# Second group's weights in six transfers by parts, V's first pieces projected sooner, two shares on GpSimd

## The chip, the cores and the metric

The kernel runs on one core of a Trainium2 chip. The metric is the device time of one execution in microseconds. The engines are called by the names of the profile: PE (TensorE) for matmuls and transposes, DVE (VectorE), ACT (ScalarE), POOL (GpSimd), and SP, whose queue issues nearly all transfers.

## What is computed

One transformer layer on x of (4, 256, 256), in float32. A bidirectional WKV scan of a side input conditions x; its result goes through causal attention with 16 heads of 128; a second scan conditions the sum, and a mixture of eight experts (top two) follows. Cut to what matters:

```python
def attention(x, W_K, W_Q, W_V, W_O):
    k = einsum('ihd,bpd->biph', W_K, x); q = einsum('ihd,bpd->biph', W_Q, x); v = einsum('ihd,bpd->biph', W_V, x)
    scores = einsum('biph,biqh->biqp', k, q)            # causal mask, then softmax(scores / sqrt(d_head))
    z = einsum('biqp,biph->biqh', softmax(masked), v)
    return einsum('df,bqf->bqd', W_O, z_flat)
x = x + attention(wkv(x, f, f, w, u, cond), W_K, W_Q, W_V, W_O)
x = x + experts(wkv(x, f, f, w2, u2, cond), gate_w, expert_w, expert_b)
```

## The kernel before

Each engine has one list of instructions, written out by hand, and takes it in order; semaphores join the lists. The attention is cut into 16 blocks, each a group of four heads (0 to 3) and one of four batches, and a block into four units, one head each: 64 units, u = 0 to 63. The first block is (group 0, batch 0), the second (group 1, batch 0).

Every product is made in three passes over a high and a low part of each operand. So each tile that PE reads is split first: ACT copies it to the high part, and DVE (from PSUM) or POOL (from SBUF) subtracts that copy for the low part. For a unit u:

- `project_qk(u)` on PE, then `qk_high(u)` on ACT (L646) and `qk_low(u)` on DVE (L895);
- `scores(u)` on PE, `maxima(u)` on DVE (L882 to L886), `exps(u)` on ACT (L658, in two parts), `reciprocals(u)` on DVE (L891);
- the shares: the first third of the row on ACT (L665), the other two thirds on ACT (L667) for the units in `SHARES_ACT` and on POOL (L433) for the others;
- `turn(u)` on PE, three transposes (L1163), `pT_high(u)` on ACT (L673), `pT_low(u)` on DVE (L904);
- `values(u)` on PE (L1179 to L1182), `z_high(u)` on ACT (L680), `z_low(u)` on DVE (L909), `z_last(u)` on POOL (L439).

Each block also needs V in two pieces: `project_v(i, t)` on PE into the single bank psV, `v_high(i, t)` on ACT (L652), `v_low(i, t)` on DVE (L899). `values(u)` waits for both pieces of its block and for `pT_low(u)`.

The weights of one group, 2 MB, come into one tile `raw` with the slots Q, K, V and O: Q and K in one transfer of 1 MB (`load_qk`), V and O in one of 512 KB each. A group is then split in eight parts by `refill`, four for Q and K (one head each), two for V, two for O: a copy on ACT (L519) and a subtraction on POOL (L398), 128 x 512 numbers each. A slot of `raw` is loaded again when POOL has done all of its parts. The loads stand in the list of SP, so a load that waits holds those behind it.

```python
        def load_qk(g):
            if g:
                sp.wait_ge(wlo_qk, g * GH)
            sp.dma_start(raw[:, SLOT_Q:SLOT_K + 1], ap["weights"][g, :, SLOT_Q:SLOT_K + 1]).then_inc(raw_qk, 16)
```

Where in the lists of ACT and POOL a refill stands is set by the tables `REFILL_ACT` and `REFILL_POOL`: kind, group, part, unit, and the place in the unit. The place "M" is behind `exps(u)` on ACT and ahead of the shares on POOL, "E" is at the unit's end. The pieces of the scans (`COND_DVE_AT`, `COND_ACT_AT`, `COND_POOL_AT`) are placed in the same way. PE's list is written out call by call up to unit 8, and by a loop from unit 9. Before unit 0 the first scan is computed, and the refills of group 0 are made (Q, K and V, six parts, then O).

Of the kernel before, what the change touches and what calls it, by code (L numbers as in the profile page):

```python
# [26 lines left out]
P = 128  # L27
B, T, C = 4, 256, 256
TD = 64
H, DH = 16, 128  # L30
# [41 lines left out]
COND_POOL_AT = {  # L72
# [10 lines left out]
REFILL_ACT = (  # L83
    ("qk", 1, 0, 0, "E"),
    ("qk", 1, 1, 0, "E"),
    ("v", 1, 0, 1, "M"),
    ("qk", 1, 2, 1, "E"),
    ("v", 1, 1, 1, "M"),
    ("qk", 1, 3, 3, "E"),
    ("o", 1, 0, 9, "M"),  # L90
# [26 lines left out]
REFILL_POOL = (  # L117
    ("o", 0, 0, 2, "E"),
    ("o", 0, 1, 6, "E"),
    ("qk", 1, 0, 0, "M"),  # L120
    ("qk", 1, 1, 0, "M"),
    ("v", 1, 0, 0, "M"),
    ("qk", 1, 2, 3, "M"),
    ("v", 1, 1, 3, "M"),
    ("qk", 1, 3, 3, "E"),
    ("o", 1, 0, 9, "M"),
# [40 lines left out]
def build(nc, ctx, ap):  # L167
# [3 lines left out]
    def sem(name):  # L171
        return ctx.enter_context(nc.semaphore(name))
# [86 lines left out]
    in_f0, in_f1, in_f23, in_x0, in_x1, in_x23 = (sem(f"in_{n}") for n in ("f0", "f1", "f23", "x0", "x1", "x23"))  # L259
    raw_v, raw_qk, raw_o = sem("raw_v"), sem("raw_qk"), sem("raw_o")  # L260
    consts, const_step, ones_set, tsummed = sem("consts"), sem("const_step"), sem("ones_set"), sem("tsummed")
    pre_dve, pre_act, rested = sem("pre_dve"), sem("pre_act"), sem("rested")
# [63 lines left out]
    def _(sp):  # L326
# [16 lines left out]
        def load_f(lo, hi, landed):  # L343
            sp.dma_start(fT[:, lo:hi], ap["fT"][:, lo:hi]).then_inc(landed, 16)
# [12 lines left out]
        load_x(1, 2, in_x1)  # L357
        load_qk(1)
        load_v(1)
        load_f(2, 4, in_f23)  # L360
        load_o(1)
        load_x(2, 4, in_x23)
        sp.dma_start(gate_w[:], ap["gate_w"]).then_inc(in_late, 16)
# [148 lines left out]
    def _(act):  # L512
        def refill(kind, g, part):
            landed, hi = {"v": (raw_v, whi_v), "qk": (raw_qk, whi_qk), "o": (raw_o, whi_o)}[kind]
            act.wait_ge(landed, g * 16 + 16)
            if g > 1:
                freed, per_block = {"v": (v_done, TT), "qk": (qk_done, GH), "o": (o_done, CB)}[kind]
                act.wait_ge(freed, per_block * (LAST_BLOCK[g - 2] + 1))
            act.activation(w_view(w_hi[:, g % 2], kind, part), w_view(raw, kind, part), ACT.Copy).then_inc(hi, 1)  # L519
# [193 lines left out]
        first_y_high(1)  # L713
        for part in range(2):
            refill("o", 0, part)
        qk_high(0)
        qk_high(1)
        do(-1, "E")
        for u in range(UNITS):
            i, h = u // GH, u % GH  # L720
            if u >= 2:
                pT_high(u - 2)
            exps(u)
            if 1 <= h <= TT and i > 0:
                v_high(i, h - 1)
            do(u, "M")
            if u + 2 < UNITS:
                qk_high(u + 2)
            if 1 <= h <= TT and i == 0:
                v_high(i, h - 1)  # L730
            if u >= 3:
                z_high(u - 3)
            shares(u)
            do(u, "E")
        pT_high(62)
# [19 lines left out]
    def _(dve):  # L755
# [264 lines left out]
        for u in range(UNITS):  # L1020
            maxima(u)
            if u >= 2:
                pT_low(u - 2)
            do(u, "M")
            reciprocals(u)
            do(u, "V")
            i, h = u // GH, u % GH
            if 1 <= h <= TT and i > 0:
                v_low(i, h - 1)
            if u + 2 < UNITS:  # L1030
                qk_low(u + 2)
            if 1 <= h <= TT and i == 0:
                v_low(i, h - 1)
            if u >= 3:
                z_low(u - 3)
            do(u, "E")
# [52 lines left out]
    def _(pe):  # L1089
# [192 lines left out]
        scores(0)  # L1282
        project_qk(2)
        turn(0)
        scores(1)
        project_qk(3)
        project_v(0, 0)
        project_qk(4)
        scores(2)
        project_v(0, 1)  # L1290
        scores(3)
        turn(1)
# [142 lines left out]
def lay_out(inputs):  # L1435
# [47 lines left out]
```

## Time and profile before

| | |
|---|---|
| Median of 3 runs | 359.25 us (359.11 to 359.72) |
| The profiled execution | 359.07 us |
| Its span in the profile | 357.2 us |
| Busy: PE, DVE, ACT, POOL | 95%, 86%, 70%, 63% |
| Mean granted clock of PE | 0.995 |
| DMA | 14.14 MB, 40 GB/s over the span |

The profile shows one execution. Busy time is a share of the span; the start of an instruction is counted from the span's start. Where an engine sat idle before an instruction, the timeline gives the time and what ended it. Instructions that follow each other overlap a little, so the step from one start to the next is shorter than an instruction's own time. PE's clock is given as a share of full speed.

### The profile page before, as it was taken

To read this page: it belongs to the slowest core of one execution; us is meant where nothing else is said; L and a number is where in the kernel's file an instruction comes from. 1 tells how busy PE (TensorE), PEld (TensorE's weight loads), DVE (VectorE), ACT (ScalarE), POOL (GpSimd) and SP (SyncE) were. 2 spreads that over 40 slices of the span, in tenths; PEclk is the share of its full clock that TensorE was granted. 3 is DMA by queue.
4 is the path that set the end of the run, shared out by engine and by line. 5 is a ranking of instruction groups with operands and counts; after the bars stand their busy time and mean duration, and the time that the engine had idled before them with its cause. 6 is when DMAs were issued, how large, how long until landed. Compare 5 with 4: busy or idle time off the path is not lost.

```text
span 357.2 us, 7425 instructions
## 1 busy us (share of the span) xinstructions
PE 339.4 (95%) x2396; PEld 316.5 (89%) x2396; DVE 308.4 (86%) x888; ACT 251.7 (70%) x685; POOL 223.5 (63%) x237
## 2 busy tenths in 40 slices
PE   0877999999999999999999999999999999999996
PEld 0766989999999999999999999999999989888885
DVE  4987998999999899999998999898756796879865
ACT  5879887989788969887968897888857856321000
POOL 5967887865856597978957996685863635121000
PEclk9999899999999999999999999999999999999999
DMA  4570008100000000013100013100000000000000
GB/s 149 204 237 3 0 2 290 55 15 2 2 0 3 1 2 2 0 61 118 38 22 3 2 50 130 60 2 0 3 2 1 2 0 3 0 0 31 30 31 29
DMA packets 4549, 14.14 MB, mean 40 GB/s; under 512 B 776, under 2 KB 1824, under 8 KB 3872
## 3 DMA queue, kind: packets, MB, share of 16 engines
q1 hardware_dynamic: 4368, 13.67, 11.4%
q8 instruction: 20, 0.33, 0.4%
q14 instruction: 17, 0.14, 0.1%
q10 hardware_dynamic: 144, 0.01, 0.0%
HBM read 12.61 MB, written 1.05 MB: 38 GB/s over the span
## 4 chain that ended last, share of the span: by engine, by line
PE 86%; DVE 8%; ACT 3%; issue 1%; DMA 1%; POOL 0%; DVEq 0%; POOLq 0%
PE psQK L1093 10%; PE psQK L1095 10%; PE psQK L1094 10%; PE psT L1163 6%; PE psS L1093 5%; PE psO L1093 5%; PE psO L1094 4%; PE psO L1095 4%; PE psV L1093 4%; PE psZ L1179 4%; PE psV L1094 4%; PE psV L1095 4%; PE psS L1095 4%; PE psS L1094 4%; PE psS L1148 2%; PE psZ L1181 2%
## 5 line engine op out<-in xcount | busy, mean ns | idle before, releaser
L433 POOL TENSOR_SCALAR prob<-prob,rsum 128x256 f32<-128x256 f32 x60 | 59.7, 995 | 45.2 <-DVE rsum L891 44.9
L658 ACT ACTIVATE prob<-prob,ntop 128x256 f32<-128x256 f32 (+1 forms) x128 | 57.2, 449 | 33.7 <-DVE ntop L883 33.4
L1093 PE MATMUL psQK<-y_hi,w_hi 128*128 128x256 f32 x256 | 73.4, 287 | 0.9 <-DVE y_lo L813 0.9
L1095 PE MATMUL psQK<-y_hi,w_lo 128*128 128x256 f32 x256 | 72.7, 284 | 0.0
L1094 PE MATMUL psQK<-y_lo,w_hi 128*128 128x256 f32 x256 | 72.6, 284 | 0.0
L439 POOL TENSOR_TENSOR z_lo<-z_lo,z_two 128x256 fp32r<-128x256 f32 x64 | 48.9, 763 | 26.0 <-DVE z_lo L909 25.9
L398 POOL TENSOR_TENSOR w_lo<-raw,w_hi 128x512 fp32r<-128x512 f32 x40 | 52.3, 1324 | 5.5 <-ACT w_hi L519 5.4
L1093 PEld LDWEIGHTS psQK<-y_hi,w_hi 128*128 128x128 f32 x256 | 49.1, 192 | 2.7 <-POOL w_lo L398 0.8
L1094 PEld LDWEIGHTS psQK<-y_lo,w_hi 128*128 128x128 f32 x256 | 49.2, 192 | 1.1
L895 DVE TENSOR_TENSOR qk<-psQK,qk 128x512 fp32r<-128x512 f32 x64 | 43.6, 682 | 7.1 <-ACT qk L646 6.6
L1095 PEld LDWEIGHTS psQK<-y_hi,w_lo 128*128 128x128 f32 x256 | 49.1, 192 | 0.0
L646 ACT ACTIVATE qk<-psQK 128x512 fp32r<-128x512 f32 x64 | 37.4, 584 | 6.5 <-PE psQK L1095 6.0
L680 ACT ACTIVATE z_two<-psZ 128x512 fp32r<-128x512 f32 x64 | 37.7, 590 | 4.3 <-PE psZ L1182 4.3
L904 DVE TENSOR_TENSOR pT<-psT,pT 128x384 fp32r<-128x384 f32 x64 | 35.4, 553 | 4.8 <-ACT pT L673 4.5
L1093 PE MATMUL psO<-z_two,w_hi 128*128 128x256 f32 x128 | 37.6, 294 | 0.0
L1095 PE MATMUL psO<-z_two,w_lo 128*128 128x256 f32 x128 | 36.2, 283 | 0.0
L1094 PE MATMUL psO<-z_lo,w_hi 128*128 128x256 f32 x128 | 36.2, 283 | 0.0
L673 ACT ACTIVATE pT<-psT 128x384 fp32r<-128x384 f32 x64 | 30.8, 481 | 5.3 <-PE psT L1163 5.1
L1163 PE MATMUL psT<-identf,prob 128*128 128x128 f32 x192 | 32.4, 278 | 1.8 <-ACT prob L667 1.7
L665 ACT ACTIVATE prob<-prob,rsum 128x128 f32<-128x128 f32 x64 | 25.4, 397 | 4.1 <-DVE rsum L891 4.1
L1179 PE MATMUL psZ<-pT,v_hi 128*128 128x512 f32 x64 | 25.4, 397 | 2.5 <-issue 2.4
L1093 PE MATMUL psV<-w_hi,y_hi 128*128 128x512 f32 (+1 forms) x66 | 26.3, 399 | 0.5 <-DVE v_lo L899 0.5
(172 smaller groups left out, 1042.5 us busy)
## 6 DMA issues: line engine op xcount, KB each, us to landing
raw<-in_weights SPq DMA_DIRECT2D x5, 1024.0 KB, 6.4
raw<-in_weights SPq DMA_DIRECT2D x10, 512.0 KB, 4.2
out<-fT SPq DMA_DIRECT2D x8, 128.0 KB, 1.7
fT<-in_fT SPq DMA_DIRECT2D x2, 256.0 KB, 5.5
xT<-in_xT SPq DMA_DIRECT2D x2, 256.0 KB, 6.7
fT<-in_fT SPq DMA_DIRECT2D x1, 512.0 KB, 5.5
xT<-in_xT SPq DMA_DIRECT2D x1, 512.0 KB, 5.3
expert_b<-in_expert_b SPq DMA_DIRECT2D x2, 8.0 KB
```

What stands on the lines that cost most here:

```text
L398: pool.tensor_tensor(w_view(w_lo[:, g % 2], kind, part), w_view(raw, kind, part), w_view(w_hi[:, g % 2], kind, part).bitcast(F32), ALU.sub ...
L433: pool.tensor_scalar(prob[:, k, P:3 * P], prob[:, k, P:3 * P], rsum[:, k, 1:2], None, ALU.mult).then_inc(shared, 1)
L439: pool.tensor_tensor(z_lo[:, i % 2, h], z_lo[:, i % 2, h].bitcast(F32), z_two[:, i % 2, h, 1].bitcast(F32), ALU.add).then_inc(z_ready, 1)
L646: act.activation(qk_hi[:, u % 2], psQK[u % 2][:], ACT.Copy).then_inc(qk_hi_done, 1)
L658: ins = act.activation(prob[:, k, lo:hi], prob[:, k, lo:hi], ACT.Exp, scale=-1.0, bias=ntop[:, k, q:q + 1], accum_out=ssum[:, k, q:q + 1])
L680: act.activation(z_two[:, i % 2, h], halves(psZ), ACT.Copy).then_inc(z_hi_done, 1)
L895: dve.tensor_tensor(qk_lo[:, u % 2], psQK[u % 2][:], qk_hi[:, u % 2].bitcast(F32), ALU.subtract).then_inc(qk_ready, 1)
L1093: pe.matmul(out, ah, bh, start=first and k == 0, stop=False)
L1094: pe.matmul(out, ah, bl, start=False, stop=False)
L1095: ins = pe.matmul(out, al, bh, start=False, stop=last and k == n - 1)
L1163: ins = pe.transpose(psT[:, n * P:(n + 1) * P], prob[:, u % 2, c * P:(c + 1) * P], identf[:])
L1179: pe.matmul(psZ[:], v_hi[:, i % 2, 0, heads], pT[:, k, :, P:3 * P], start=True, stop=False)
```

## The change

The 1 MB transfer of Q and K of group 1 becomes four of 256 KB, one for each head, each waiting only for its own part of group 0; V's 512 KB becomes two of 256 KB. Each has a semaphore of its own. For that the host lays Q and K out by head, and `raw` is read by head. On SP's list xT's last load moves ahead of `load_o(1)`. On ACT's list the refills of group 1 move: two Q and K parts take the place of the two O parts ahead of `qk_high(0)`, the other two and V's first part stand behind `qk_high(1)`, ahead of `exps(0)`; the O parts of group 0 go to units 4 and 5. On POOL's list the four Q and K parts of group 1 stand together in unit 0, V's parts behind them, the O parts of group 0 both in unit 6. On PE's list `project_v(0, 0)` moves ahead of `turn(0)` and `project_v(0, 1)` ahead of `project_qk(4)`; `v_high` and `v_low` of block 0 come earlier on ACT and DVE. The second share of units 2 and 3 moves from ACT to POOL.

```diff
@@ COND_POOL_AT
-    1: (("clamp", 0, "M"), ("den", 0, "E"), ("eukv", 2, "E"), ("num", 2, "E"), ("y_low", 5, "M")),
+    1: (("clamp", 0, "M"), ("den", 0, "E"), ("eukv", 2, "M"), ("num", 2, "E"), ("y_low", 5, "M")),
@@ REFILL_ACT = (
-    ("qk", 1, 0, 0, "E"),
-    ("qk", 1, 1, 0, "E"),
-    ("v", 1, 0, 1, "M"),
-    ("qk", 1, 2, 1, "E"),
     ("v", 1, 1, 1, "M"),
-    ("qk", 1, 3, 3, "E"),
+    ("o", 0, 0, 4, "E"),
+    ("o", 0, 1, 5, "E"),
     ("o", 1, 0, 9, "M"),
@@ REFILL_POOL = (
-    ("o", 0, 0, 2, "E"),
-    ("o", 0, 1, 6, "E"),
     ("qk", 1, 0, 0, "M"),
     ("qk", 1, 1, 0, "M"),
-    ("v", 1, 0, 0, "M"),
-    ("qk", 1, 2, 3, "M"),
-    ("v", 1, 1, 3, "M"),
-    ("qk", 1, 3, 3, "E"),
+    ("qk", 1, 2, 0, "M"),
+    ("qk", 1, 3, 0, "M"),
+    ("v", 1, 0, 0, "E"),
+    ("v", 1, 1, 1, "M"),
+    ("o", 0, 0, 6, "M"),
+    ("o", 0, 1, 6, "E"),
@@
-SHARES_ACT = (0, 1, 2, 3)
+SHARES_ACT = (0, 1)
@@ build
+    raw_qk_second = [sem(f"raw_qk_second{h}") for h in range(GH)]
+    raw_v_second = [sem(f"raw_v_second{c}") for c in range(CB)]
...
+    raw_by_head = raw[:, SLOT_Q:SLOT_K + 1].rearrange("p s c n -> p (s c n)").rearrange(
+        "p (h s c n) -> p h s c n", h=GH, s=2, c=CB)
+
     def w_view(t, kind, part):
+        if kind == "qk" and t is raw:
+            return raw_by_head[:, part]
@@ SP
-        load_qk(1)
-        load_v(1)
+        for h in range(GH):
+            sp.wait_ge(wlo_qk, h + 1)
+            sp.dma_start(raw_by_head[:, h], ap["weights"][1, :, SLOT_Q:SLOT_K + 1].rearrange("p s c n -> p (s c n)").rearrange(
+                "p (h n) -> p h n", h=GH)[:, h].rearrange("p (s c n) -> p s c n", s=2, c=CB)).then_inc(raw_qk_second[h], 16)
+        for c in range(CB):
+            sp.wait_ge(wlo_v, c + 1)
+            sp.dma_start(raw[:, SLOT_V, c], ap["weights"][1, :, SLOT_V, c]).then_inc(raw_v_second[c], 16)
         load_f(2, 4, in_f23)
+        load_x(2, 4, in_x23)
         load_o(1)
-        load_x(2, 4, in_x23)
@@ ACT, refill
-            act.wait_ge(landed, g * 16 + 16)
+            if g == 1 and kind == "qk":
+                act.wait_ge(raw_qk_second[part], 16)
+            elif g == 1 and kind == "v":
+                act.wait_ge(raw_v_second[part], 16)
+            else:
+                act.wait_ge(landed, 16 * g if g > 1 and kind != "o" else 16 * g + 16)
@@ ACT, its list
-        for part in range(2):
-            refill("o", 0, part)
+        for h in range(2):
+            refill("qk", 1, h)
         qk_high(0)
         qk_high(1)
+        for h in range(2, GH):
+            refill("qk", 1, h)
+        refill("v", 1, 0)
...
-            if 1 <= h <= TT and i == 0:
-                v_high(i, h - 1)
             if u >= 3:
                 z_high(u - 3)
             shares(u)
+            if u < TT:
+                v_high(0, u)
@@ DVE, its list
             maxima(u)
+            if 1 <= u <= TT:
+                v_low(0, u - 1)
...
-            if 1 <= h <= TT and i == 0:
-                v_low(i, h - 1)
@@ PE, its list
         project_qk(2)
+        project_v(0, 0)
         turn(0)
         scores(1)
         project_qk(3)
-        project_v(0, 0)
-        project_qk(4)
         scores(2)
         project_v(0, 1)
+        project_qk(4)
         scores(3)
@@ lay_out
+    by_head = weights[:, :, SLOT_Q:SLOT_K + 1].reshape(GROUPS + 1, P, 2, CB, GH, DH).transpose(0, 1, 4, 2, 3, 5)
+    weights[:, :, SLOT_Q:SLOT_K + 1] = np.ascontiguousarray(by_head).reshape(GROUPS + 1, P, 2, CB, GH * DH)
```

The tables say little of what stands next to what, so the lists themselves follow at three places. The line numbers of the changed kernel differ (L533 is the copy of a refill, L660 `qk_high`, L672 `exps`, L666 `v_high`, L679 and L681 the shares, L687 `pT_high`; on POOL L407 is a refill, L426 and L430 are `den` and `eukv` of the second scan, L435 `num`, L442 the share).

ACT, from `first_y_high(1)` to `exps(0)`, before:

```order
L709 ACTIVATE y_hi<-psO 128x256
L519 ACTIVATE w_hi<-raw 128x512 x2
L646 ACTIVATE qk<-psQK 128x512 x2
L658 ACTIVATE prob,ssum<-prob,ntop 128x256
L658 ACTIVATE prob,ssum<-prob,ntop 128x128
```

and now:

```order
L723 ACTIVATE y_hi<-psO 128x256
L533 ACTIVATE w_hi<-raw 128x4x128 x2
L660 ACTIVATE qk<-psQK 128x512 x2
L533 ACTIVATE w_hi<-raw 128x4x128 x2
L533 ACTIVATE w_hi<-raw 128x512
L672 ACTIVATE prob,ssum<-prob,ntop 128x256
L672 ACTIVATE prob,ssum<-prob,ntop 128x128
```

Two copies of Q and K parts stand where those of O were, and two more and one of V have come ahead of `exps(0)`.

ACT, from `exps(1)` to the first part of `exps(2)`, before:

```order
L658 ACTIVATE prob,ssum<-prob,ntop 128x256
L658 ACTIVATE prob,ssum<-prob,ntop 128x128
L519 ACTIVATE w_hi<-raw 128x512 x2
L646 ACTIVATE qk<-psQK 128x512
L652 ACTIVATE v_hi<-psV 128x512
L665 ACTIVATE prob<-prob,rsum 128x128
L667 ACTIVATE prob<-prob,rsum 128x256
L519 ACTIVATE w_hi<-raw 128x4x128
L673 ACTIVATE pT<-psT 128x384
L658 ACTIVATE prob,ssum<-prob,ntop 128x256
```

and now:

```order
L672 ACTIVATE prob,ssum<-prob,ntop 128x256
L672 ACTIVATE prob,ssum<-prob,ntop 128x128
L533 ACTIVATE w_hi<-raw 128x512
L660 ACTIVATE qk<-psQK 128x512
L679 ACTIVATE prob<-prob,rsum 128x128
L681 ACTIVATE prob<-prob,rsum 128x256
L666 ACTIVATE v_hi<-psV 128x512
L687 ACTIVATE pT<-psT 128x384
L672 ACTIVATE prob,ssum<-prob,ntop 128x256
```

Of three weight copies one is left, and the copy of V's piece (now the second, before the first) stands behind the shares.

POOL, from `clamp` of the second scan on, before:

```order
L412 TENSOR_SCALAR tiles<-tiles 128x512
L398 TENSOR_TENSOR w_lo<-raw,w_hi 128x4x128 x2
L398 TENSOR_TENSOR w_lo<-raw,w_hi 128x512
L417 TENSOR_TENSOR tiles<-tiles 128x512
L421 TENSOR_TENSOR tiles<-tiles,fT 128x512
L426 TENSOR_TENSOR tiles<-tiles 128x512
L398 TENSOR_TENSOR w_lo<-raw,w_hi 128x512
L398 TENSOR_TENSOR w_lo<-raw,w_hi 128x4x128
L398 TENSOR_TENSOR w_lo<-raw,w_hi 128x512
L408 TENSOR_TENSOR tiles<-tiles,fT 128x512
```

and now:

```order
L421 TENSOR_SCALAR tiles<-tiles 128x512
L407 TENSOR_TENSOR w_lo<-raw,w_hi 128x4x128 x4
L426 TENSOR_TENSOR tiles<-tiles 128x512
L407 TENSOR_TENSOR w_lo<-raw,w_hi 128x512 x2
L430 TENSOR_TENSOR tiles<-tiles,fT 128x512
L442 TENSOR_SCALAR prob<-prob,rsum 128x256
L435 TENSOR_TENSOR tiles<-tiles 128x512
L442 TENSOR_SCALAR prob<-prob,rsum 128x256
L417 TENSOR_TENSOR tiles<-tiles,fT 128x512
```

All six parts of group 1 now stand ahead of `eukv`, and the shares of units 2 and 3 (L442) have come in around `num`.

## Rows read from the trace of the kernel before

**Rows 1.** Windows: stretch, length, busy us (and instructions) by engine, PEclk, DMA share, GB/s.
```profile
36.00:40.00 4.00, 4.00 (x23) 4.00 (x22) 4.00 (x8) 4.00 (x13) 2.57 (x3) 0.57 0.00 0
36.00:48.00 12.00, 11.32 (x73) 10.45 (x72) 12.00 (x29) 10.83 (x31) 9.01 (x10) 0.86 0.00 0
52.00:340.00 288.00, 287.55 (x2098) 270.86 (x2097) 255.06 (x764) 209.97 (x579) 183.40 (x183) 1.00 0.09 29
```
**Rows 2.** Timeline of PE: start us, us, instruction, [idle before, releaser].
```profile
24.07 0.41 PE L1163 MATMUL psT<-identf,prob 128*128 128x128 f32 x2 [1.68 <-ACT prob L667]
26.46 0.40 PE L1093 MATMUL psV<-w_hi,y_hi 128*128 128x512 f32 x1
...
27.84 0.28 PE L1093 MATMUL psQK<-y_hi,w_hi 128*128 128x256 f32 x1
...
34.78 0.47 PE L1179 MATMUL psZ<-pT,v_hi 128*128 128x512 f32 x1 [2.38 <-issue]
...
47.63 0.47 PE L1093 MATMUL psV<-w_hi,y_hi 128*128 128x512 f32 x1 [0.54 <-DVE v_lo L899]
...
55.72 0.36 PE L1093 MATMUL psO<-z_two,w_hi 128*128 128x256 f32 x1
```
**Rows 3.** Timeline of DVE, 35.7 to 47.3 us.
```profile
35.77 0.56 DVE L904 TENSOR_TENSOR pT<-psT,pT 128x384 fp32r<-128x384 f32 x1 [0.34 <-ACT pT L673]
...
46.82 0.67 DVE L899 TENSOR_TENSOR v_lo<-psV,v_hi 128x512 fp32r<-128x512 f32 x1
```
**Rows 4.** Timeline of ACT, 18.6 to 34.2 us.
```profile
18.66 1.31 ACT L646 ACTIVATE qk<-psQK 128x512 fp32r<-128x512 f32 x2 [0.49 <-PE psQK L1095]
...
21.66 0.51 ACT L658 ACTIVATE prob<-prob,ntop 128x256 f32<-128x256 f32 x1 [1.69 <-DVE ntop L883]
...
25.88 0.51 ACT L658 ACTIVATE prob<-prob,ntop 128x256 f32<-128x256 f32 x1 [0.20 <-DVE ntop L883]
...
26.78 1.14 ACT L519 ACTIVATE w_hi<-raw 128x512 fp32r<-128x512 f32 x2
27.82 0.57 ACT L646 ACTIVATE qk<-psQK 128x512 fp32r<-128x512 f32 x1
...
30.80 0.51 ACT L658 ACTIVATE prob<-prob,ntop 128x256 f32<-128x256 f32 x1 [0.34 <-DVE ntop L883]
...
32.98 0.58 ACT L652 ACTIVATE v_hi<-psV 128x512 fp32r<-128x512 f32 x1
33.45 0.39 ACT L665 ACTIVATE prob<-prob,rsum 128x128 f32<-128x128 f32 x1
33.74 0.50 ACT L667 ACTIVATE prob<-prob,rsum 128x256 f32<-128x256 f32 x1
```
**Rows 5.** Timeline of POOL, the six refills of group 0, and the sixth.
```profile
12.10 7.66 POOL L398 TENSOR_TENSOR w_lo<-raw,w_hi 128x512 fp32r<-128x512 f32 x6
...
18.29 1.47 POOL L398 TENSOR_TENSOR w_lo<-raw,w_hi 128x512 fp32r<-128x512 f32 x1
```
**Rows 6.** Timeline of the SP queue: issue us, us.
```profile
0.72 0.39 SPq L344 DMA_DIRECT2D fT<-in_fT  x1
...
19.79 0.33 SPq L336 DMA_DIRECT2D raw<-in_weights  x1
```
**Rows 7.** Tile queries, issue to landing: fT issued at 0.72; raw at 19.79; fT at 5.20.
```profile
DMA to landing us min/median/max: 3.1/3.1/3.1
...
DMA to landing us min/median/max: 4.5/4.5/4.5
...
DMA to landing us min/median/max: 7.8/7.8/7.8
```
**Rows 8.** The page, part 6: DMA issues, KB each, median us from issue to landing.
```profile
out<-fT SPq DMA_DIRECT2D x8, 128.0 KB, 1.7
```
**Rows 9.** Timeline of POOL, 51 to 54 us.
```profile
51.20 0.93 POOL L433 TENSOR_SCALAR prob<-prob,rsum 128x256 f32<-128x256 f32 x1
52.10 1.30 POOL L398 TENSOR_TENSOR w_lo<-raw,w_hi 128x512 fp32r<-128x512 f32 x1
```

## The prediction, made before the changed kernel had run

> **What bounds the kernel now.** I read the busy shares first (TensorE is busy in 95% of the span, as the table above has it), then the windows, to see where the other 5% lie. From 52 to 340 us TensorE is busy in 287.55 of 288.00 us [rows 1]: there nothing but its own work sets the pace, and whatever shift it enters with, it leaves with. The change touches only what stands ahead of that. So the question is one number: how much earlier does TensorE enter the gapless part?
>
> The timeline of TensorE shows its waits there [rows 2]: 1.68 us ahead of `turn(0)` at 24.07 (for ScalarE's share), 2.38 us ahead of `values(0)` at 34.78, and 0.54 us ahead of `project_v(1, 1)` at 47.63, for VectorE's `v_low(1, 0)`. The last is the one that counts. From 36 to 48 us VectorE is busy in 12.00 of 12.00 us, while TensorE spends 36 to 40 at a granted clock of 0.57 (of its two levels, 1.2 and 2.4 GHz, mostly the lower, after the 2.38 us wait) and is idle for 12.00 - 11.32 = 0.68 us all the same [rows 1]. VectorE works one unbroken list there, from `pT_low(1)` at 35.77 to `v_low(1, 0)` at 46.82 [rows 3]; none of its instructions is changed. Its first one waited 0.34 us for ScalarE's `pT_high(1)`. So the path into the gapless part is ScalarE until 35.8, then VectorE until 47.5, then TensorE. A microsecond saved on TensorE in the middle is worth nothing by itself; one saved on ScalarE ahead of `pT_high(1)` is worth a microsecond at the end.
>
> **The change, part by part.**
>
> *V's pieces earlier, TensorE.* A V piece is 27.84 - 26.46 = 1.38 us of matmuls [rows 2]. The first now runs in the 1.68 us wait ahead of `turn(0)`: cost 0. If that wait were gone it would cost its 1.38 us. The 2.38 us wait ahead of `values(0)` goes, since both `v_low` are done before `pT_low(0)`. Gain on TensorE up to 3.8 us, at the end 0 by itself: TensorE only comes sooner to where it waits for VectorE.
>
> *ScalarE between `exps(1)` and `pT_high(1)`.* This is the term that counts.
> - From `exps(1)` at 25.88 to `exps(2)` at 30.80 it has three weight copies of group 1 in 4.92 us; one (V's second part) stays. Two at 0.52 go (two take 27.82 - 26.78 = 1.04 [rows 4]): -1.04. `v_high(0, 0)` leaves and `v_high(0, 1)` comes: 0.
> - The 0.34 us that it idled ahead of `exps(2)` goes too: `scores(2)` no longer stands behind a V piece and `project_qk(4)`. -0.34.
> - From `exps(2)` to `pT_high(1)`, `v_high(0, 1)` has left (33.45 - 32.98 = 0.47) and the second share of unit 2 is now on GpSimd (0.50 busy, of which 0.10 overlaps the next one, as with the copies: 0.40 [rows 4]). -0.87.
>
> Together -2.25 us, if `exps(1)` starts where it did.
>
> *The six transfers, and the copy ahead of `exps(0)`.* It does not start there. ScalarE takes its queue in order, and `refill("v", 1, 0)` now stands ahead of `exps(0)`, which began at 21.66 [rows 4]. Its transfer waits for GpSimd's fifth `w_lo` of group 0, done when the sixth starts, at 18.29 [rows 5]. SP issued 0.03 us behind the sixth's end at 19.76 [rows 5, 6]; I take the issue at 18.34. The time to landing of 256 KB at that moment is not in the trace. From below: 128 KB stores landed in 1.7 us [rows 8], so it might be there by 20.1, and anything up to 21.14 (21.66 less a copy of 0.52) delays nothing. From above: the 512 KB V load with company took 4.5 us [rows 7], which is 22.84 and a delay of 1.70. The nearest row is the first load of fT, 256 KB in the same 2 KB rows with nothing beside it: 3.1 us [rows 7]; I take it, and 0.1 us for the start behind it. Landed 21.5, copied from 21.6, `exps(0)` at 22.1: a delay of 0.45 us, which passes through `turn(0)`, `scores(1)` and `exps(1)` one to one.
>
> Here the Trainium skill speaks against the change: the page "DMA: Bandwidth & Descriptors", section "Measured (HBM→SBUF, 128 partitions, SWDGE, issued from GpSimd)", wants transfers batched to 1 MiB or more. By its section "Anatomy of one DMA — SWDGE (gpsimd) path", with some 2.0 us fixed and bytes at 436 GB/s, a part would land (an estimate from that page) 2.6 us after its issue, with no delay and a time of 357.0. The measured 3.1 us goes into my sum instead.
>
> The head parts have more room. The second part's `w_lo` ends at 12.10 + 2 x 1.24 = 14.6 (five of the six take 7.66 - 1.47 = 6.19 us [rows 5]); landed at 17.75, copied by 18.4, ahead of `qk_high(0)` at 18.66 [rows 4]. Cover 0.3 us; at 4.5 us to landing it would push `qk_high(0)` by about 1.1 us, less than the V part's own 1.70, and the two do not add. Cost 0.
>
> *GpSimd.* It gets two shares, some 0.93 us each [rows 9], and its copies of group 1 move together into unit 0. Units 2 and 3's shares are read by `turn(2)` and `turn(3)`. TensorE has slack there: it waits again for VectorE in any case. I cost them at 0; the cover is that slack, and without it `turn(2)` would be late by what GpSimd's list of nine instructions is late. The two O pieces now both stand in unit 6: one more `w_lo` of 1.30 us ahead of its share and the last one. `output(0, 0)` began at 55.72 [rows 2] and the last O piece was ready at 53.40 [rows 9]: 2.3 us of room, 1.0 left. Cost 0. For the same reason SP's `load_o(1)` is issued no later than before, relative to TensorE; xT's last load is now ahead of it and can only come sooner: 0.
>
> **Sum.** -2.25 + 0.45 = -1.80 us at `pT_low(1)`; VectorE's list is unchanged, so -1.80 at 47.63 and at the end. The profiled execution took 359.07 us (span 357.2 and 1.9 around it), so 357.27; it stands 0.18 below the median of 359.25. Against the median: **357.45 us**.
>
> **Rivals.**
> - *Larger: both waits and the slow clock are given back whole.* 1.68 + 2.38 us, and the 0.43 x 4.00 = 1.72 us that the clock of 0.57 took: 5.8 us, 353.5. For it: the waits and the clock are in the rows. Against: VectorE's 12.00 of 12.00 [rows 1] would have to shrink. The Trainium skill ("TensorE: Matmul & The Clock Gate", "Part 1: The HAM clock gate (the "warmup" mystery)") has TensorE fall to half its clock after idling and makes removing the idle time worth that much; the trace agrees on the fall and not on its worth here. Chance 0.05.
> - *No change: the slow clock moves to where TensorE sets the end.* TensorE still idles between 30 and 46 us, in other pieces. If the clock is granted low once it has entered the gapless part, it costs the same 1.72 us and leaves 0.1: 359.2. Against it: from 40 to 48 us the clock was whole again, (12 x 0.86 - 4 x 0.57) / 8 = 1.0 [rows 1], though TensorE still waited there. Chance 0.12.
> - *No change: the start of VectorE's list is held by something else*, such as GpSimd's `den(1)`, behind four copies now, or by a ScalarE wait that my subtraction misses. It takes 1.1 us or more of it; about 358.9. Chance 0.06.
> - *Slower: V's first part lands late.* The copy blocks ScalarE's queue, hence `exps(0)`, everything behind it and TensorE. The time is 357.0 plus the landing's delay beyond 21.14 us: even at 23.4 (5.1 us after issue), slower by over 0.2% from 24.1 (5.8 us). The row for it: the 256 KB load of fT at 5.20, behind three loads of 1.8 MB together, took 7.8 us [rows 7]; that gives 26.1 and a time of 362.0. Against it: only a 256 KB part issued 1.2 us earlier is ahead of it now. Chance 0.10.
>
> **How the numbers follow.** My forecast has 0.67: a gain between 0.55 (4.5 us to landing, 358.7) and 2.25 (no delay, 357.0). A measurement of this kernel can tell about 0.2%, 0.72 us, from no change; so faster takes the forecast and the larger rival, 0.72, same the two in the middle, 0.18, slower 0.10. The range goes from 356.7 (no delay, and 0.3 for the spread of the runs) to 359.3 (the clock case); 0.15 lies outside.
>
> **What would show it.** Right: `exps(0)` starts at about 22.1 behind a V copy that waited for its transfer; the wait ahead of `turn(0)` is about 0.8; none is left ahead of `values(0)`; `exps(2)` at 29.9, `pT_low(1)` at 34.0; VectorE without a gap from there; `project_v(1, 1)` at 45.8, again behind `v_low(1, 0)`; TensorE gapless after that, `output(0, 0)` at 53.9 without a wait. Wrong: `project_v(1, 1)` earlier than 44 (VectorE did not bound), a granted clock under 0.9 after 46 us, a wait for `w_lo` ahead of `output(0, 0)`, or ScalarE idle before a weight copy by more than 1.5 us.

## The result and the profile after

The change makes the kernel slower: 360.21 us in the median of 15 runs (359.82 to 361.13) against 359.18 (359.05 to 360.07) in 15 runs of the kernel before, a ratio of 1.0031 with a 95% interval of 1.0022 to 1.0040. The runs of the changed kernel lie in two heaps, eight from 359.82 to 360.21 and seven from 361.06 to 361.13. The profiled execution, 361.09 us with a span of 359.3, is one of the upper heap; it stands 2.02 us above the profiled 359.07 of before. The median of 360.21 is the highest run of the lower heap; against the upper heap, differences are some 0.9 us larger than against this median.

Windows of the profile after, with the columns of [rows 1]:

```profile
24.00:28.00 4.00, 3.13 (x25) 2.96 (x25) 4.00 (x5) 1.46 (x4) 4.00 (x4) 1.00 0.29 100
...
36.00:40.00 4.00, 2.77 (x20) 2.41 (x20) 4.00 (x11) 2.71 (x9) 3.04 (x3) 1.00 0.00 2
36.00:48.00 12.00, 8.57 (x58) 7.37 (x59) 12.00 (x33) 9.23 (x27) 6.65 (x7) 1.00 0.00 1
60.00:340.00 280.00, 279.46 (x2037) 262.95 (x2037) 247.92 (x746) 205.79 (x566) 179.63 (x179) 1.00 0.08 25
```

The frame of the prediction holds. From 60 to 340 us TensorE is still gapless, and from 36 to 48 us VectorE is still busy in 12.00 of 12.00 us. The granted clock is whole from 36 to 40 us, where it was 0.57 [rows 1]; what TensorE gained by that it spent waiting, 12.00 - 8.57 = 3.43 us idle instead of 0.68. So again what counts first is the moment at which TensorE enters the gapless part. The odd row is the first: from 24 to 28 us VectorE was busy all the time, and with five instructions.

Timeline of TensorE after, the rows that answer [rows 2]:

```profile
24.43 0.52 PE L1180 MATMUL psT<-identf,prob 128*128 128x128 f32 x3 [0.59 <-ACT prob L681]
...
33.08 0.48 PE L1196 MATMUL psZ<-pT,v_hi 128*128 128x512 f32 x1
...
49.24 0.47 PE L1110 MATMUL psV<-w_hi,y_hi 128*128 128x512 f32 x1 [0.54 <-DVE v_lo L916]
...
57.50 0.36 PE L1110 MATMUL psO<-z_two,w_hi 128*128 128x256 f32 x1
```

`turn(0)` waited 0.59 us instead of 1.68, `values(0)` not at all and ran 1.70 us sooner. But `project_v(1, 1)` began at 49.24 instead of 47.63, behind the same `v_low(1, 0)`. Between the two lies most of what was lost: 1.61 us of the 2.02. The other 0.4 came behind that point and is taken up under "The account".

Timeline of ScalarE after: the copy of V's first part, `exps(0)` and `exps(1)`.

```profile
21.60 0.63 ACT L533 ACTIVATE w_hi<-raw 128x512 fp32r<-128x512 f32 x1 [0.54 <-DMA raw<-in_weights]
22.14 0.49 ACT L672 ACTIVATE prob<-prob,ntop 128x256 f32<-128x256 f32 x1
28.13 0.51 ACT L672 ACTIVATE prob<-prob,ntop 128x256 f32<-128x256 f32 x1 [2.67 <-DVE ntop L900]
```

V's part was there at 21.6 and `exps(0)` started at 22.14, as forecast. `exps(1)`, forecast at 25.88 + 0.45 = 26.33, came at 28.13, for want of VectorE's maxima. What VectorE did instead stands in its timeline, the two scans of the recurrence in each direction (after):

```profile
24.23 3.34 DVE L791 TENSOR_TENSOR_SCAN tiles<-decay,tiles 128x256 f32<-128x256 f32 x2
...
28.84 0.67 DVE L794 TENSOR_TENSOR_SCAN tiles<-decay,psO 128x256 f32<-128x256 f32 x1
29.43 0.66 DVE L794 TENSOR_TENSOR_SCAN tiles<-decay,psZ 128x256 f32<-128x256 f32 x1
...
33.14 2.99 DVE L794 TENSOR_TENSOR_SCAN tiles<-decay,tiles 128x256 f32<-128x256 f32 x2 [0.23 <-ACT tiles L536]
```

and the same scans before:

```profile
23.77 1.26 DVE L774 TENSOR_TENSOR_SCAN tiles<-decay,tiles 128x256 f32<-128x256 f32 x2
...
25.98 0.68 DVE L777 TENSOR_TENSOR_SCAN tiles<-decay,psO 128x256 f32<-128x256 f32 x1
26.58 0.66 DVE L777 TENSOR_TENSOR_SCAN tiles<-decay,psZ 128x256 f32<-128x256 f32 x1
...
32.23 1.27 DVE L777 TENSOR_TENSOR_SCAN tiles<-decay,tiles 128x256 f32<-128x256 f32 x2 [0.23 <-ACT tiles L522]
```

Two pairs of scans, unchanged in the code, take 3.34 and 2.99 us instead of 1.26 and 1.27: 3.80 us more. With the forecast's -1.80 that makes +2.00, and +2.02 was measured. (That the two agree so well is in part luck, as the account below shows.) The two scans between them, whose second input comes from PSUM, take 0.67 us either way. What differs for the pairs is GpSimd's timeline, before:

```profile
25.25 3.83 POOL L398 TENSOR_TENSOR w_lo<-raw,w_hi 128x512 fp32r<-128x512 f32 x3 [2.67 <-ACT w_hi L519]
29.02 1.30 POOL L417 TENSOR_TENSOR tiles<-tiles 128x512 f32<-128x512 f32 x1
30.27 1.30 POOL L421 TENSOR_TENSOR tiles<-tiles,fT 128x512 f32<-128x512 f32 x1
33.58 1.27 POOL L426 TENSOR_TENSOR tiles<-tiles 128x512 f32<-128x512 f32 x1 [2.01 <-DVE tiles L777]
```

and after:

```profile
22.72 5.92 POOL L407 TENSOR_TENSOR w_lo<-raw,w_hi 128x512 fp32r<-128x512 f32 x4
30.16 1.30 POOL L426 TENSOR_TENSOR tiles<-tiles 128x512 f32<-128x512 f32 x1 [1.52 <-DVE tiles L794]
31.43 2.53 POOL L407 TENSOR_TENSOR w_lo<-raw,w_hi 128x512 fp32r<-128x512 f32 x2
33.92 1.67 POOL L430 TENSOR_TENSOR tiles<-tiles,fT 128x512 f32<-128x512 f32 x1
```

Before, both pairs (23.77 to 25.03 and 32.23 to 33.50) fell wholly into stretches in which GpSimd was idle, 2.67 and 2.01 us long. Now the four copies for Q and K fill the first, and V's copies with `eukv` the second. The scans from PSUM ran beside GpSimd's copies before (25.98 and 26.58, in its stretch from 25.25) and took no longer for it. GpSimd pays as well: four copies take 5.92 us where three took 3.83, which for four would be 5.1, and `eukv` 1.67 instead of 1.30.

So the theory to test (**A**): a VectorE instruction with both inputs in SBUF and a GpSimd instruction with two inputs hinder each other; the price is all of the 3.80 us, and the forecast -1.80 is there underneath. Two rivals, named as in the expectations below: the scans are slowed by the transfers of those microseconds (**B**), or the late V part in ScalarE's list holds everything up and is the whole loss (**C**).

### The profile page after: what moved, and what is told of

It is laid out like the page before. It is cut to its first block, busy times and chain, and to the rows that moved or that the text cites. A ratio compares the mean times of both kernels' runs of the same rounds, so it can differ in the third digit from the quotient of the medians.

```text
span 359.3 us, 7429 instructions
## 1 busy us (share of the span) xinstructions
PE 339.6 (95%) x2396; PEld 315.2 (88%) x2396; DVE 313.2 (87%) x888; ACT 251.2 (70%) x683; POOL 227.7 (63%) x239
## 3 DMA queue, kind: packets, MB, share of 16 engines
HBM read 12.61 MB, written 1.05 MB: 38 GB/s over the span
## 4 chain that ended last, share of the span: by engine, by line
PE 84%; DVE 8%; POOL 3%; DMA 2%; ACT 2%; issue 1%; DVEq 0%; POOLq 0%
PE psQK L1110 9%; PE psQK L1112 9%; PE psQK L1111 9%; PE psT L1180 6%; PE psO L1110 5%; PE psS L1110 5%; PE psO L1111 4%; PE psO L1112 4%; PE psV L1110 4%; PE psZ L1196 4%; PE psV L1111 4%; PE psV L1112 4%; PE psS L1112 4%; PE psS L1111 4%; PE psZ L1198 2%; PE psZ L1197 2%
## 5 line engine op out<-in xcount | busy, mean ns | idle before, releaser
L442 POOL TENSOR_SCALAR prob<-prob,rsum 128x256 f32<-128x256 f32 x62 | 62.2, 1003 | 45.6 <-DVE rsum L908 45.3
L672 ACT ACTIVATE prob<-prob,ntop 128x256 f32<-128x256 f32 (+1 forms) x128 | 57.2, 448 | 34.9 <-DVE ntop L900 34.6
L407 POOL TENSOR_TENSOR w_lo<-raw,w_hi 128x512 fp32r<-128x512 f32 x40 | 53.2, 1345 | 2.8 <-ACT w_hi L533 2.5
L660 ACT ACTIVATE qk<-psQK 128x512 fp32r<-128x512 f32 x64 | 37.5, 586 | 6.1 <-PE psQK L1112 5.7
L687 ACT ACTIVATE pT<-psT 128x384 fp32r<-128x384 f32 x64 | 30.8, 481 | 5.2 <-PE psT L1180 5.1
L679 ACT ACTIVATE prob<-prob,rsum 128x128 f32<-128x128 f32 x64 | 25.4, 397 | 5.1 <-DVE rsum L908 5.0
```

Of the source, the lines that this page charges most:

```text
L407: pool.tensor_tensor(w_view(w_lo[:, g % 2], kind, part), w_view(raw, kind, part), w_view(w_hi[:, g % 2], kind, part).bitcast(F32), ALU.sub ...
L442: pool.tensor_scalar(prob[:, k, P:3 * P], prob[:, k, P:3 * P], rsum[:, k, 1:2], None, ALU.mult).then_inc(shared, 1)
L660: act.activation(qk_hi[:, u % 2], psQK[u % 2][:], ACT.Copy).then_inc(qk_hi_done, 1)
L672: ins = act.activation(prob[:, k, lo:hi], prob[:, k, lo:hi], ACT.Exp, scale=-1.0, bias=ntop[:, k, q:q + 1], accum_out=ssum[:, k, q:q + 1])
```

## The experiments

Lines differ by a few from kernel to kernel, since each edit adds some. Durations of the scans are from the profiled execution of that run.

**GpSimd kept off both pairs.** The changed kernel, with two waits in GpSimd's list and three copies set later:

```diff
 REFILL_POOL = (
     ("qk", 1, 0, 0, "M"),
+    ("scans", 1, 5, 0, "M"),
     ("qk", 1, 1, 0, "M"),
     ("qk", 1, 2, 0, "M"),
-    ("qk", 1, 3, 0, "M"),
-    ("v", 1, 0, 0, "E"),
-    ("v", 1, 1, 1, "M"),
+    ("v", 1, 0, 1, "M"),
+    ("scans", 1, 9, 1, "E"),
+    ("v", 1, 1, 2, "E"),
+    ("qk", 1, 3, 3, "E"),
...
+        def behind_scans(count):
+            pool.wait_ge(c_dve[1], count)
```

> The changed kernel, but GpSimd waits with its copies until VectorE's scans of the second scan step that read and write SBUF are done (the two at 24.2 us and the two at 33.1 us). Theory A (those scans and GpSimd's two-operand work slow each other down: 3.34 and 2.99 us for pairs that took 1.26 before): both pairs are back at 1.26 to 1.3 us, project_v(1, 1) moves from 49.24 to about 45.8, and the time is my forecast's, 357.3 to 357.8 us. Theory B (the scans were slowed by the transfers that land in SBUF at the time, f and x for batches 2 and 3 and the parts of V): the first pair stays above 3 us, and the time stays within 0.7 us of the changed kernel's 360.2. Theory C (the late V part in ScalarE's queue is the whole loss): nothing moves, 360.2.

It takes 357.49 us (ratio 0.9950, 0.9936 to 0.9964): 2.7 us less than the change as made, faster than both kernels, and within 0.04 us of the forecast. Its rows for the pairs, and for the entry of TensorE:

```profile
23.89 1.47 DVE L799 TENSOR_TENSOR_SCAN tiles<-decay,tiles 128x256 f32<-128x256 f32 x2
...
31.02 1.27 DVE L802 TENSOR_TENSOR_SCAN tiles<-decay,tiles 128x256 f32<-128x256 f32 x2 [0.23 <-ACT tiles L544]
```
```profile
45.55 0.47 PE L1118 MATMUL psV<-w_hi,y_hi 128*128 128x512 f32 x1 [0.53 <-DVE v_lo L924]
```

The forecast had 45.8 for that last row. The first pair is not quite free, 1.47 us instead of 1.26: GpSimd's first copy stands ahead of the wait and ran until 24.22. That the time meets the forecast to 0.04 us is partly luck: `exps(0)` came at 21.78, with 0.12 us of delay instead of the 0.45 in the sum, and some 0.4 us were lost behind `project_v(1, 1)` (see the account).

**One pair at a time.** The changed kernel with GpSimd off the first pair alone,

```diff
     ("qk", 1, 0, 0, "M"),
+    ("scans", 1, 5, 0, "M"),
     ("qk", 1, 1, 0, "M"),
```

> The changed kernel, with GpSimd kept off the first pair of SBUF scans only (its second copy of group 1 waits for them); V's two copies then fall on the second pair. Theory A with both pairs on the path: first pair 1.3 to 1.5 us, second about 3.0, so 357.5 plus 1.7 us, 358.9 to 359.4 us. If the second pair is hidden (its delay covered by another wait): 357.4 to 357.8 us.

and off the second alone:

```diff
-    ("v", 1, 0, 0, "E"),
-    ("v", 1, 1, 1, "M"),
+    ("scans", 1, 9, 0, "E"),
+    ("v", 1, 0, 2, "E"),
+    ("v", 1, 1, 3, "E"),
```

> The changed kernel, with GpSimd kept off the second pair only (V's copies, eukv and the shares stand behind those scans). Theory A: first pair 2.5 to 3.3 us, second 1.27, so 357.5 plus 1.2 to 2.1 us, 358.7 to 359.6 us. If only the second pair were on the path: 357.5 us.

The first takes 358.87 us (0.9988, 0.9979 to 0.9997), pairs of 1.26 and 2.80; the second 359.43 (1.0005, 0.9996 to 1.0014), in the profiled run of 358.44 pairs of 2.36 and 1.27. That run is one of the two fastest of eleven (358.35 and 358.44, the others 359.38 to 359.81), so its trace shows the lower heap of this kernel. Each pair carries its own part of the loss.

**The collision alone, in the kernel before.** Two more GpSimd instructions of 128x512 in the gap of 2.67 us; what they compute is read by nobody. Once with two inputs:

```diff
+        def beside_scans():
+            for k in range(2):
+                pool.tensor_tensor(num2[:, k], cols(fT, 0), cols(fT, 1), ALU.subtract)
+
+        at(0, "M", beside_scans)
```

> The kernel before, with two GpSimd tensor_tensor subtractions of 128 x 512 (two operands from SBUF, results nobody reads) in the gap of its list from 22.6 to 25.2 us, where the scans at 23.77 run. Theory A: the pair of scans takes 3 to 3.4 us instead of 1.26, exps(1) starts about 1.9 us later, the time is 360.8 to 361.3 us. Theories B and C: the scans stay at 1.26 and the time at 359.2, since no transfer and no ScalarE work is added.

and once with one:

```diff
+                pool.tensor_scalar(num2[:, k], cols(fT, 0), 1.0, None, ALU.mult)
```

> As e4_two_inputs, with tensor_scalar (one operand from SBUF) in place of tensor_tensor. If it is the second operand that collides, the scans stay near 1.26 us (as at 50.09 us in the kernel before, beside a tensor_scalar) and the time at 359.2; if any GpSimd work does it, the scans take 3 us and the time is 361.

With two inputs the pair takes 2.51 us instead of 1.26, and the time is 359.73 (1.0014, 1.0004 to 1.0024). Nothing of the change is in this kernel, so neither its transfers nor the late V part nor the new lists are needed to lengthen the scans: rivals B and C fall as accounts of them. (B fell in the first experiment too, which left the transfers of that time in place.) Both forecasts were too high, 3 to 3.4 us for the pair and 360.8 to 361.3 for the time. `exps(1)` came 1.06 us late, at 26.94, but `project_v(1, 1)` only 0.60 (48.23), presumably since part of it fell on time in which ScalarE and TensorE had waited anyway. With one input the pair takes 1.67, neither the 1.26 nor the 3 us that the two cases had, and the time, 359.20 (1.0002, 0.9993 to 1.0012), can't be told from before. Its second scan, and the GpSimd instruction beside it:

```profile
24.43 1.07 DVE L780 TENSOR_TENSOR_SCAN tiles<-decay,tiles 128x256 f32<-128x256 f32 x1
```
```profile
24.34 1.49 POOL L463 TENSOR_SCALAR num<-fT 128x512 f32<-128x512 f32 x1
```

**V's first part out of the way.** The changed kernel with ScalarE's copy of that part behind unit 0 instead of ahead of `exps(0)`:

```diff
 REFILL_ACT = (
+    ("v", 1, 0, 0, "E"),
     ("v", 1, 1, 1, "M"),
...
         for h in range(2, GH):
             refill("qk", 1, h)
-        refill("v", 1, 0)
```

> The changed kernel with the copy of V's first part (group 1) behind unit 0 instead of ahead of exps(0) on ScalarE. Theory A: exps(0) at 21.66 instead of 22.14, 0.48 us sooner; the scans still fall beside GpSimd's copies and stay above 3 us; 359.5 to 359.9 us, a gain of some 0.5. Theory C: the whole loss goes, 357 to 358 us.

359.93 us (1.0018, 1.0008 to 1.0027). `exps(0)` is back at 21.73, the pairs take 2.52 and 2.99. Rival C wanted 357 to 358. The forecast by A had both pairs above 3 us; the first one fell as in the lower heap. The same edit on top of the first experiment:

> e1_apart with the copy of V's first part (group 1) behind unit 0 on ScalarE. If the transfer of that part still holds exps(0) back (0.48 us in the changed kernel), 0.1 to 0.5 us under e1_apart, 357.0 to 357.4 us; e1_apart's trace has exps(0) at 21.78, only 0.1 late, so near the upper end.

357.47 us (0.9946, 0.9933 to 0.9960), no gain over 357.49, where 0.1 to 0.5 was expected. In the changed kernel the V part can cost more than its delay, as it also shifts the scans against GpSimd's copies: its removal is worth 1.2 us against the upper heap and nothing against the lower one (359.82 to 360.21). With scans and copies apart it costs nothing that can be measured.

**Parts of the change alone, in the kernel before.** V's pieces earlier in the lists of TensorE, ScalarE and VectorE, the refills and shares as before:

```diff
         project_qk(2)
+        project_v(0, 0)
         turn(0)
         scores(1)
         project_qk(3)
-        project_v(0, 0)
-        project_qk(4)
         scores(2)
         project_v(0, 1)
+        project_qk(4)
```

> The kernel before with only V's first pieces projected sooner (TensorE, ScalarE and VectorE lists), no other transfers, tables or shares. The waits of 1.68 and 2.38 us on TensorE shrink by some 3 us together. By my sum that is worth 0.34 to 0.8 us at the end (v_high leaves the stretch ahead of pT_high(1)): 358.4 to 358.9 us. If TensorE's waits were worth their length, 356.5 us. If the scans move onto GpSimd's work: 359.2 or more.

358.34 us (0.9975, 0.9966 to 0.9984), a gain of 0.8 us. That is the two terms of the sum which belong to it, 0.34 of idle time and 0.47 of `v_high(0, 1)`. Both pairs of scans kept 1.26 and 1.27.

And the shares alone:

```diff
-SHARES_ACT = (0, 1, 2, 3)
+SHARES_ACT = (0, 1)
```

> The kernel before with only the second shares of units 2 and 3 on GpSimd. ScalarE is 0.40 us shorter ahead of pT_high(1); by my sum the end comes 0.4 us sooner, 358.8 us, unless turn(2) or turn(3) waits for GpSimd; if those waits reach the end, 359.2 or more.

361.12 us (1.0052, 1.0037 to 1.0068), 2 us slower. Its timelines of GpSimd and VectorE at the second pair:

```profile
32.07 0.93 POOL L433 TENSOR_SCALAR prob<-prob,rsum 128x256 f32<-128x256 f32 x1 [1.78 <-DVE rsum L891]
32.96 1.26 POOL L421 TENSOR_TENSOR tiles<-tiles,fT 128x512 f32<-128x512 f32 x1
```
```profile
32.20 2.57 DVE L777 TENSOR_TENSOR_SCAN tiles<-decay,tiles 128x256 f32<-128x256 f32 x2 [0.24 <-ACT tiles L522]
```

The share of unit 2 waited for its reciprocal with `eukv` queued behind it, and so set `eukv`, done at 31.57 before, onto the scans. The line of the diff that moves `eukv` by one place in its unit puts it ahead of the share; it does not keep it off the scans.

The time had been expected at 358.8. The pair is 1.30 us longer, and of that `pT_low(1)` at 36.62 shows 0.85 against before; `project_v(1, 1)`, at 49.70, is 2.07 us late. The rest was lost between the two, in this kernel's windows

```profile
36.00:40.00 4.00, 3.95 (x17) 3.89 (x18) 3.56 (x9) 2.31 (x7) 4.00 (x5) 0.50 0.00 2
40.00:44.00 4.00, 4.00 (x28) 3.96 (x27) 3.32 (x10) 3.67 (x11) 2.62 (x3) 0.76 0.00 0
```

TensorE had waited 3.66 us ahead of `values(0)` (2.38 before) and then had a granted clock of 0.50 and 0.76, where it was 0.57 [rows 1] and 1.00 before. VectorE, unbroken there before, idled for 0.44 + 0.68 = 1.12 us. So a low clock does cost time once TensorE is what the others wait for. That it is the whole of the 1.22 us lost there was not tried.

**Why two heaps.** The changed kernel once more, one execution; it fell into the lower heap, 359.80 us. Each heap is thus known from one trace.

> The changed kernel once more. Its 15 runs lie in two heaps, 359.82 to 360.21 and 361.06 to 361.13 us. Theory A: the two differ in how the first pair of scans falls on GpSimd's copies: in a run of 359.9 us the pair takes about 2.5 us (as in e3_v_behind) instead of 3.34, and exps(0) or the scans start at another time. Otherwise both pairs are as in the first profile and the 1.2 us lie elsewhere.

Here the x2 and x4 groups are to be taken apart. Single instructions at the first pair in the upper heap (the profile after), VectorE and GpSimd:

```profile
24.23 1.71 DVE L791 TENSOR_TENSOR_SCAN tiles<-decay,tiles 128x256 f32<-128x256 f32 x1
25.87 1.71 DVE L791 TENSOR_TENSOR_SCAN tiles<-decay,tiles 128x256 f32<-128x256 f32 x1
```
```profile
24.12 1.28 POOL L407 TENSOR_TENSOR w_lo<-raw,w_hi 128x512 fp32r<-128x512 f32 x1
25.35 1.68 POOL L407 TENSOR_TENSOR w_lo<-raw,w_hi 128x512 fp32r<-128x512 f32 x1
26.99 1.65 POOL L407 TENSOR_TENSOR w_lo<-raw,w_hi 128x512 fp32r<-128x512 f32 x1
```

and in the lower heap:

```profile
23.98 0.73 DVE L791 TENSOR_TENSOR_SCAN tiles<-decay,tiles 128x256 f32<-128x256 f32 x1
24.63 1.71 DVE L791 TENSOR_TENSOR_SCAN tiles<-decay,tiles 128x256 f32<-128x256 f32 x1
```
```profile
24.12 1.66 POOL L407 TENSOR_TENSOR w_lo<-raw,w_hi 128x512 fp32r<-128x512 f32 x1
25.75 1.67 POOL L407 TENSOR_TENSOR w_lo<-raw,w_hi 128x512 fp32r<-128x512 f32 x1
```

The copy of V's part on ScalarE, in the lower heap (21.60 in the upper):

```profile
21.35 0.63 ACT L533 ACTIVATE w_hi<-raw 128x512 fp32r<-128x512 f32 x1 [0.29 <-DMA raw<-in_weights]
```

Scans and copies take turns, one whole instruction each. In the upper heap the first scan is issued 0.11 us behind the second copy's start and ends at 25.94, 0.54 us after that copy's end at 25.40; the third copy, issued at 25.35, ends at 27.03, and the second scan 0.55 later, at 27.58. In the lower heap the first scan is issued 0.14 us ahead of the second copy, goes first and takes 0.73; now the copy waits, and only one copy stands between the two scans. A shift of 0.25 us (V's part was copied at 21.35 instead of 21.60) is thus worth nearly a whole copy, 2.35 us instead of 3.34. The Trainium skill states this as an exclusive lock, on the page "SBUF — State Buffer", section "🔬 SBUF: two separate sides": of a VectorE instruction with two SBUF inputs and a GpSimd instruction that reads SBUF, whichever starts first has the shared ports for its whole length, and the other is blocked until then. These rows agree for instructions of two inputs on both sides.

**The lock put to a test.** If whole instructions take turns, shorter ones block for less, though the work is the same. The changed kernel with each of the six copies cut into two instructions:

```diff
+            if g == 1 and kind in ("qk", "v"):
+                n = to.shape[1] // 2
+                pool.tensor_tensor(to[:, :n], a[:, :n], b[:, :n], ALU.subtract)
+                pool.tensor_tensor(to[:, n:], a[:, n:], b[:, n:], ALU.subtract).then_inc(lo, 1)
```

> The changed kernel, with each of GpSimd's six weight copies of group 1 cut into two instructions of half the columns; the work is the same. Theory A, sharpened by the starts of the single instructions in the two traces of the changed kernel: a scan with both operands in SBUF and a GpSimd copy never run together, the one that starts later waits until the other has ended (scan issued at 24.23, 0.11 us behind the second copy's start: 1.71 us; issued at 23.98, ahead of that start at 24.12: 0.65). Then each scan waits for at most half a copy, some 0.74 us (what GpSimd's 128x256 sum of z takes): the first pair takes 1.9 to 2.5 us instead of 2.35 or 3.34, and the runs no longer lie in two heaps 1.2 us apart, but between 359.3 and 360.1. Rival: the two engines slow each other in proportion while they overlap; then the size of the pieces changes nothing, the pair stays at 2.35 or 3.34 and the time at 359.8 or 361.1, or a little more, because GpSimd's list has six instructions more.

358.49 us (0.9979, 0.9970 to 0.9988; 11 runs from 358.39 to 358.70): six instructions more on GpSimd, 1.7 us faster than the change, one heap. The rival of a slow-down in proportion falls. Both lie below what was expected, 1.9 to 2.5 us for the first pair and 359.3 to 360.1 for the time: the first pair took 1.76 us, and the second, which the sum had left as it was, shrank too, from 2.99 to 2.03. Scans and halves at the first pair:

```profile
24.12 0.68 DVE L796 TENSOR_TENSOR_SCAN tiles<-decay,tiles 128x256 f32<-128x256 f32 x1
24.72 1.16 DVE L796 TENSOR_TENSOR_SCAN tiles<-decay,tiles 128x256 f32<-128x256 f32 x1
```
```profile
24.21 1.13 POOL L410 TENSOR_TENSOR w_lo<-raw,w_hi 128x256 fp32r<-128x256 f32 x1
25.29 1.12 POOL L411 TENSOR_TENSOR w_lo<-raw,w_hi 128x256 fp32r<-128x256 f32 x1
26.38 0.74 POOL L410 TENSOR_TENSOR w_lo<-raw,w_hi 128x256 fp32r<-128x256 f32 x1
```

A blocked scan takes 1.16 instead of 1.71, a blocked half 1.13 where a free one takes 0.74.

**The account.** For every kernel with ScalarE's list of the change (in two of them V's copy stands later): -2.25, plus the delay of `exps(0)` against 21.66, plus what both pairs take over 2.53 us. Beside it stand the shift of `project_v(1, 1)` against 47.63 and that of the whole time, the profiled execution less 359.07.

| Kernel | `exps(0)` | Both pairs | By the account | `project_v(1, 1)` | Whole time |
|---|---|---|---|---|---|
| The change, upper heap | 22.14 | 3.34 + 2.99 | +2.03 | +1.61 | +2.02 |
| The change, lower heap | 21.89 | 2.35 + 2.98 | +0.78 | +0.35 | +0.73 |
| V's part behind | 21.73 | 2.52 + 2.99 | +0.80 | +0.39 | +0.79 |
| Second pair free | 22.12 | 2.36 + 1.27 | -0.69 | -0.96 | -0.63 |
| Copies in halves | 22.03 | 1.76 + 2.03 | -0.62 | -1.05 | -0.61 |
| First pair free | 22.18 | 1.26 + 2.80 | -0.20 | -0.43 | 0.00 |
| Both free | 21.78 | 1.47 + 1.27 | -1.92 | -2.08 | -1.66 |
| Both free, V's part behind | 21.75 | 1.47 + 1.27 | -1.95 | -2.10 | -1.67 |

Five of the whole times agree with the account within 0.06 us, and the other three lie 0.20 to 0.28 above it. But the agreement of the five is made of two errors of opposite sign. Up to `project_v(1, 1)` each kernel gains 0.15 to 0.43 us more than the account has. A part of a long pair is hidden: the first pair of the changed kernel is 2.08 us longer, and the step from `exps(0)` to `exps(1)` grew from 4.22 to 5.99 us, by 1.77; in "both free" the pair's extra 0.21 us left that step at 4.22. Behind `project_v(1, 1)` all eight then lose 0.3 to 0.4 us: one matmul of TensorE stands at 320.09 before and at 322.10 after, 272.46 and 272.86 us behind `project_v(1, 1)`. The kernel that only has V's pieces sooner does not lose this (319.39 - 46.97 = 272.42).

In the changed kernel there is a third meeting in that stretch. The two O copies of GpSimd now both stand in unit 6, where VectorE has scans again; `z_last(3)` stands behind the second copy. The first two of those scans, and `z_last(3)`, after, then the same two scans before:

```profile
55.80 2.11 DVE L794 TENSOR_TENSOR_SCAN tiles<-decay,tiles 128x256 f32<-128x256 f32 x2
```
```profile
56.23 1.12 POOL L448 TENSOR_TENSOR z_lo<-z_lo,z_two 128x256 fp32r<-128x256 f32 x1
```
```profile
54.19 1.26 DVE L777 TENSOR_TENSOR_SCAN tiles<-decay,tiles 128x256 f32<-128x256 f32 x2
```

"Both free" has it too, with 2.10 us for that pair. No run keeps GpSimd off this pair, so that it is the cause of the last 0.4 us is not shown.

## Why the prediction was wrong, point by point

- **What bounds the kernel**: right. The gapless part, the wait for `v_low(1, 0)` at its entry, VectorE's unbroken 12.00 us, and a clock whose gain is worth nothing by itself all stand in the profile after. Where the clock is low for longer, as with the shares alone, it does cost.
- **ScalarE's terms, -2.25**: right in sum. In "both free" the steps from `exps(1)` to `exps(2)` and on to `pT_low(1)` are 3.61 and 4.08 us instead of 4.92 and 4.97, together -2.20; the part on V alone gave 0.8 for its 0.81. The 357.49 measured there for 357.45 forecast says less, as other terms cancel in it.
- **The late V part, +0.45**: right in size in the upper heap, 22.14 - 21.66 = 0.48, from the landing in 3.2 us where 3.1 was taken; in the other kernels with this copy there it was 0.12 to 0.52. The 2.6 us that the prediction estimated from the Trainium skill ("DMA: Bandwidth & Descriptors", "Anatomy of one DMA — SWDGE (gpsimd) path") were too short for the 3.2 us measured; that section is on transfers issued by GpSimd, and these are issued by SP. Missing was that a shift has a second price where it decides which of two instructions goes first.
- **GpSimd, cost 0, and "VectorE's list is unchanged, so -1.80"**: this step failed. The instructions were unchanged, their durations were not: the two pairs of scans took 3.34 and 2.99 us instead of 1.26 and 1.27. They were read from a trace in which GpSimd idled beside them, and the change fills that very time. The step missed 3.80 us of VectorE's time in the profiled execution, of which some 3.4 reached `project_v(1, 1)`, at +1.61 us instead of -1.80. The text named the cover for GpSimd's list (TensorE's slack) and asked who waits for it, not whom it disturbs.
- **The rivals**: none had the mechanism. The slower one, V's part landing late, did not happen: the part was there at 21.6. The one on GpSimd had its `den(1)` come late and hold VectorE's list; `den(1)` came late because of the scans, not the reverse.
- **The O pieces in unit 6, cost 0, and "-1.80 at 47.63 and at the end"**: missed by 0.4 us, the part lost behind `project_v(1, 1)`. The prediction gave room to the last O piece, but `output(0, 0)` also needs `z_last(3)`, which stands behind that piece on GpSimd and took 1.12 us instead of 0.74. It was done at 57.35, and `output(0, 0)` stands at 57.50, 8.26 us behind `project_v(1, 1)` instead of 8.09 [rows 2]. That is 0.17 us; the rest comes by 67 us.

The trace of before had the price, 100 us further on. Single instructions at 127 us, VectorE and GpSimd, before the change:

```profile
127.08 0.68 DVE L777 TENSOR_TENSOR_SCAN tiles<-decay,tiles 128x256 f32<-128x256 f32 x1
127.68 1.72 DVE L777 TENSOR_TENSOR_SCAN tiles<-decay,tiles 128x256 f32<-128x256 f32 x1
```
```profile
127.16 1.69 POOL L417 TENSOR_TENSOR tiles<-tiles 128x512 f32<-128x512 f32 x1
```

The same picture as in the lower heap: the scan goes first, GpSimd's instruction takes 1.69 instead of 1.30, the next scan 1.72 instead of 0.68. The group of this line, 26 scans, has a median of 677 ns and a maximum of 1717, and such a maximum asks for a look at the other engine. With these rows, the price was to be had ahead: one or two waits of 1.72 - 0.68 = 1.04 us for each pair, +2.1 to +4.2, and 359.6 to 361.7 instead of 357.45.

## What to carry to other kernels

Before work is moved into an idle stretch of GpSimd, look at what VectorE runs there; where its instruction has two inputs in SBUF, each meeting costs up to the rest of the other's instruction, on both engines, and counts nearly in full where VectorE bounds. Read a duration's maximum beside its median, and take the long ones apart against the other engine's timeline. Where a meeting can't be avoided, cut the instruction of the engine that has room (here 1.7 us for six more instructions), or better, order the two by a wait (2.7 us).

## What the runs showed of the hardware

- Scans and two-input GpSimd instructions with their operands in SBUF run one at a time: 0.68 us free, 1.71 behind a copy of 1.28, 1.16 behind one of 0.74. A shift of 0.25 us in the start moved the pair from 2.35 to 3.34 us and the time from 359.80 to 361.09, in two profiled executions of the same kernel.
- A one-input GpSimd instruction hinders less than its length. In the experiment with one input, the scan issued at 24.43, 0.09 us behind the start at 24.34 of a TENSOR_SCALAR of 1.49 us, was done at 25.50, 0.33 us before it: the pair of 1.67 us holds 1.07 for this scan instead of 1.71. The Trainium skill's rule of the whole instruction (same page and section as above) does not agree with this number. The kernel before shows it as well, for a scan that reads both inputs from SBUF and writes to PSUM: issued 0.67 us behind the start of a one-input instruction, it ran beside it in 0.70 us. What decides the part stays open.

```profile
21.76 0.70 DVE L774 TENSOR_TENSOR_SCAN psO<-decay,tiles 128x256 f32<-128x256 f32 x1
```
```profile
21.09 1.49 POOL L412 TENSOR_SCALAR tiles<-tiles 128x512 f32<-128x512 f32 x1
```

- The time to landing of V's first part differs by some 0.25 us between runs of one kernel. Why was not found.
